# Second layer's end: row transposes on TensorE for two chunks, row one-hots on VectorE alone

## What was changed

For the last two of the four chunks the rows l_n come no longer from GpSimd but from TensorE, which turns lT (weight and bias already in it) back, eight 128x128 transposes a chunk, and from ScalarE, which copies the two banks to l_n. GpSimd's add of these two chunks' hidden state to x moves behind the making of the tile numbers (rtile2_made), and the engines that later write over that space wait for it. VectorE makes the row one-hots of all 16 token tiles in one instruction. GpSimd starts the attention values of the third chunk only when the last chunk's attention normalization is ready. ScalarE applies the last chunk's normalization ahead of the third chunk's router exponential. The store of l_rows waits for the copies.

```diff
--- before.py
+++ after.py
@@ -42,7 +42,7 @@
 NPROB = 4
 SUMMED_DVE = (KT0, KT0 - 2)
 NYG = 4
-NT_DVE = 11
+ROWS_POOL = TB - 2
 EPS = 1e-5
 RSQRT_SEED = float(0x5F3759DF)
 BIG = 1e30
@@ -373,8 +373,7 @@
         rl_exp = sem("rl_exp")
         rl_summed = sem("rl_summed")
         picks2_ready = sem("picks2_ready")
-        rrow2_ready = sem("rrow2_ready")
-        rowhot2_ready = sem("rowhot2_ready")
+        rtile2_made = sem("rtile2_made")
         hots2_ready = sem("hots2_ready")
         slots2_ready = sem("slots2_ready")
         gathered2 = [sem(f"gathered2_{i}") for i in range(NXG1)]
@@ -903,6 +902,15 @@
                                          start=(k == 0), stop=(k == KC - 1))
                 last.then_inc(unit_done, 1)
 
+            def turn_rows(c):
+
+                for i in range(2):
+                    bank = ring.take(pe, ("ln", c, i))
+                    for s in (2 * i, 2 * i + 1):
+                        for k in range(KC):
+                            last = pe.transpose(bank[:, (s % 2 * KC + k) * P:(s % 2 * KC + k + 1) * P], lT[:, k, s * P:(s + 1) * P], ident[:, :])
+                    last.then_inc(unit_done, 1)
+
             turn_first(0)
             pe.wait_ge(ctx_t_loaded, 16 * KC * B)
             pe.wait_ge(ctx_n_loaded, 16 * 2 * B)
@@ -946,8 +954,10 @@
             project_out(c)
             turn_routed(c - 1)
             router2(c - 1)
+            turn_rows(c - 1)
             turn_routed(c)
             router2(c)
+            turn_rows(c)
 
 
             pe.wait_ge(picks2_ready, 1)
@@ -956,7 +966,6 @@
             pe.matmul(bank[:, 0:NT * E], ones16[:, :], earlier[:, 0:NT, :].rearrange("p t e -> p (t e)"),
                       start=False, stop=True).then_inc(unit_done, 1)
             pe.wait_ge(hots2_ready, 1)
-            pe.wait_ge(rowhot2_ready, 1)
             slot_sources(("source", 1), NSLOT1)
 
             def expert_turn(e):
@@ -1087,7 +1096,11 @@
                 if c == TB - 1:
                     for e in range(NW):
                         load_expert(e)
-                sp.wait_ge(rows_made, c + 1)
+                if c < ROWS_POOL:
+                    sp.wait_ge(rows_made, c + 1)
+                else:
+                    for i in range(2):
+                        ring.wait_evacuated(sp, ("ln", c, i))
                 sp.dma_start(l_rows.rearrange("(s c p) d -> p s c d", s=B, c=TB)[:, :, c, :], l_n[:, :, :]).then_inc(l_stored, 16)
             loaded = NW
             for j in range(len(down_units)):
@@ -1209,18 +1222,15 @@
                 if n >= COMBINED_DVE + 2:
                     combine(pool, link, n - 2)
             for c in range(TB):
+                if c == TB - 2:
+                    wait_cd(pool, ("d", TB - 1, 1))
                 attend_values(pool, link, c, VALUES_POOL[c], value_prod, att_done_pool)
-                if c < TB - 2:
+                if c < ROWS_POOL:
                     scale_rows(c)
                     add_hidden(c)
-            for c in (TB - 2, TB - 1):
-                scale_rows(c)
+            pool.wait_ge(rtile2_made, 1)
+            for c in range(ROWS_POOL, TB):
                 add_hidden(c)
-            pool.wait_ge(rrow2_ready, 1)
-            for t in range(NT_DVE, NT):
-                for k in range(2):
-                    last = pool.tensor_scalar(rowhot[:, t, k, :], iota[:, :], rrow[:, t, k:k + 1], None, ALU.is_equal)
-            last.then_inc(rowhot2_ready, 1)
             pool.wait_ge(slots2_ready, 1)
             pool.wait_ge(l_stored, 16 * TB)
 
@@ -1460,7 +1470,7 @@
                 act.wait_ge(l_ready, c + 1)
                 if c:
                     ring.wait_done(act, ("lT", c - 1, KC - 1))
-                    act.wait_ge(rows_made, c)
+                    act.wait_ge(rows_made, min(c, ROWS_POOL))
                 for s in range(B):
                     last = act.activation(l_hat[:, s, :], hid[:, c % 2, s, :], ACT.Identity,
                                           bias=shift_l[:, c % 2, s:s + 1], scale=rstd_l[:, c % 2, s:s + 1])
@@ -1491,7 +1501,9 @@
 
             def routed_turned(c):
                 for k in range(KC):
-                    if c:
+                    if c > ROWS_POOL:
+                        ring.wait_done(act, ("ln", c - 1, 1))
+                    elif c:
                         ring.wait_done(act, ("rt", c - 1))
                     key = ("lT", c, k)
                     ring.wait_done(act, key)
@@ -1504,6 +1516,14 @@
                     act.wait_ge(rl_summed, c)
                 act.activation(rl[:, 1, :, :].rearrange("p s e -> p (s e)"), rl[:, 0, :, :].rearrange("p s e -> p (s e)"),
                                ACT.Exp).then_inc(rl_exp, 1)
+
+            def rows_copied(c):
+
+                act.wait_ge(l_stored, 16 * c)
+                for i in range(2):
+                    key = ("ln", c, i)
+                    ring.wait_done(act, key)
+                    act.activation(l_n[:, 2 * i:2 * i + 2, :].rearrange("p t d -> p (t d)"), ring.bank(key), ACT.Copy).then_inc(ring.evacuated(key), 1)
 
             def context_exp(i):
                 if i >= 2:
@@ -1572,10 +1592,12 @@
             attention_turned(c)
             apply_routed(c - 1)
             routed_turned(c - 1)
+            apply_routed(c)
             router2_exp(c - 1)
-            apply_routed(c)
+            rows_copied(c - 1)
             routed_turned(c)
             router2_exp(c)
+            rows_copied(c)
 
 
             def weights_high(e):
@@ -1599,6 +1621,7 @@
 
             weights_high(0)
             expert_turned(0)
+            act.wait_ge(x3_done, TB)
             for e in range(E):
 
                 if e >= 2:
@@ -1918,7 +1941,7 @@
 
             def one_hots(dst, n, places, tiles=NT):
 
-                return dve.tensor_tensor(dst.rearrange("p t k j -> p (t k) j"), bc(iota16[:, 0:n], 1, 2 * tiles),
+                return dve.tensor_tensor(dst[:, :, :, :].rearrange("p t k j -> p (t k) j"), bc(iota16[:, 0:n], 1, 2 * tiles),
                                          bc(places[:, 0:tiles, :].rearrange("p t k -> p (t k)"), 2, n), ALU.is_equal)
 
             def tile_onehots(n, tokens):
@@ -2244,15 +2267,15 @@
             link(dve.tensor_scalar(keep[:, :, :], rank[:, :, :], float(CAP1), None, ALU.is_lt))
             link(dve.tensor_copy(rank_i[:, :, :], rank[:, :, :]))
             link(dve.tensor_scalar(part_i[:, :, :], rank_i[:, :, :], P - 1, None, ALU.bitwise_and))
-            dve.tensor_copy(rrow[:, NT_DVE:NT, :], part_i[:, NT_DVE:NT, :]).then_inc(rrow2_ready, 1)
             link(dve.tensor_copy(rrow16[:, :, :], part_i[:, :, :]))
             link(dve.tensor_scalar(part_i[:, :, :], rank_i[:, :, :], P.bit_length() - 1, None, ALU.arith_shift_right))
             link(dve.tensor_copy(rtile[:, :, :], part_i[:, :, :]))
             link(dve.scalar_tensor_tensor(rtile[:, :, :], dest_f[:, :, :], float(RT1), rtile[:, :, :], ALU.mult, ALU.add))
 
             link(dve.scalar_tensor_tensor(rtile[:, :, :], keep[:, :, :], -1000.0, rtile[:, :, :], ALU.mult, ALU.add))
-            link(dve.tensor_scalar(rtile16[:, :, :], rtile[:, :, :], 1000.0, None, ALU.add))
-            one_hots(rowhot[:, 0:NT_DVE, :, :], P, rrow16, NT_DVE)
+            dve.tensor_scalar(rtile16[:, :, :], rtile[:, :, :], 1000.0, None, ALU.add).then_inc(rtile2_made, 1)
+            dve.wait_ge(rtile2_made, 1)
+            one_hots(rowhot, P, rrow16)
             tile_onehots(NSLOT1, signed16).then_inc(hots2_ready, 1)
             link(dve.tensor_tensor(weight2[:, :, :], weight2[:, :, :], keep[:, :, :], ALU.mult))
             ring.wait_done(dve, ("source", 1))
@@ -2302,6 +2325,7 @@
 
             weights_low(0)
             expert_turned(0)
+            dve.wait_ge(x3_done, TB)
             for e in range(E):
                 dve.wait_ge(w2_high, e + 1)
                 dve.tensor_tensor(w2_parts[:, e % 2, :, 1, :], w2[:, e % NW, :, :],
@@ -2324,7 +2348,6 @@
                         else:
                             last = dve.tensor_copy(y2[:, j % 3, :], ring.bank(key)[:, 0:D])
                         last.then_inc(ring.evacuated(key), 1)
-            dve.wait_ge(x3_done, TB)
             for t in range(NT):
                 dve.wait_ge(y_both_loaded[t], 16)
                 link(dve.scalar_tensor_tensor(x[:, t, :], y_both[:, t, 0, :], weight2[:, t, 0:1], x[:, t, :], ALU.mult, ALU.add))
```

## The computation

```python
hidden_after_attn = hidden_states + proj_out
ln2 = _layernorm(hidden_after_attn, ln2_weight, ln2_bias).reshape(-1, H_)
logits = ln2 @ router_weight.T
probs = jax.nn.softmax(logits, axis=-1)
top_p, top_i = jax.lax.top_k(probs, TOP_K)
...
pos = (jnp.cumsum(onehot, axis=0) * onehot).sum(-1) - 1
keep = pos < cap
buf = buf.at[exp_idx, pos_c].add(ln2[tok] * keep[:, None].astype(dtype))
h1 = jax.nn.gelu(jnp.einsum('ech,efh->ecf', buf, moe_w1))
h2 = jnp.einsum('ecf,ehf->ech', h1, moe_w2)
...
return hidden_after_attn + moe_out.reshape(S_, B_, H_)
```

## The kernel as it stood

| | before |
|---|---|
| time, median of 3 runs | 949.56 us (949.34 to 950.16) |
| the profiled execution | 943.81 us, span 942.1 us |
| TensorE busy (matmul) | 790.8 us, 84% |
| VectorE busy | 688.7 us, 73% |
| ScalarE busy | 438.9 us, 47% |
| GpSimd busy | 301.4 us, 32% |
| mean granted TensorE clock | 0.935 |
| chain that ended last | PE 57%, DVE 20%, ACT 9%, issue 7%, POOL 4%, DMA 3% |

### Profiler output for the unedited kernel

How to read it: one execution, slowest core, us unless ns; L and a number is a source line. 1 busy time by engine, 2 the same in 40 slices (tenths; PEclk the granted TensorE clock), 3 DMA queues, 4 the chain that set the end, 5 groups by cost and what they waited for, 6 DMA issues and landing times.

```text
span 942.1 us, 12961 instructions
## 1 busy us (share of the span) xinstructions
PE 790.8 (84%) x4098; PEld 545.3 (58%) x4098; DVE 688.7 (73%) x1883; ACT 438.9 (47%) x843; POOL 301.4 (32%) x319
## 2 busy tenths in 40 slices
PE   4999999899989999789985798899955419999990
PEld 2654674376437644477762565666734407888870
DVE  5879778887887678854546665768679976777866
ACT  2378257536743573223332426363523206777750
POOL 2000010021010001365526670424241563766730
PEclk9999999999999999989997999999978558999995
DMA  8000000000000000759976310000000501755618
GB/s 265 24 1 23 23 1 23 23 23 1 23 1 1 23 1 1 290 147 292 291 155 221 104 34 0 1 23 1 23 0 0 223 20 50 253 178 200 222 54 276
DMA packets 47794, 82.88 MB, mean 88 GB/s; under 512 B 5648, under 2 KB 36368, under 8 KB 47472
## 3 DMA queue, kind: packets, MB, share of 16 engines
q1 hardware_dynamic: 39664, 60.15, 18.6%
q0 software_dynamic: 7632, 20.85, 7.6%
q10 hardware_dynamic: 432, 1.05, 0.3%
HBM read 60.14 MB, written 21.89 MB: 87 GB/s over the span
## 4 chain that ended last, share of the span: by engine, by line
PE 57%; DVE 20%; ACT 9%; issue 7%; POOL 4%; DMA 3%; SPq 0%; DVEq 0%; ACTq 0%; POOLq 0%
PE acc_psum L616 8%; PE ring_psum L604 6%; PE ring_psum L572 5%; PE ring_psum L557 4%; PE ring_psum L982 3%; PE ring_psum L844 2%; PE ring_psum L782 2%; PE ring_psum L584 2%; PE ring_psum L1004 2%; PE ring_psum L794 2%; PE acc_psum L782 2%; PE ring_psum L863 2%; ACT h_parts L1612 2%; ACT h L1610 1%; DVE prod L2128 1%
## 5 line engine op out<-in xcount | busy, mean ns | idle before, releaser
L1744 DVE TENSOR_TENSOR psums<-psums,probs 128x1024 f32<-128x1024 f32 x80 | 97.9, 1224 | 17.8 <-ACT probs L1334 10.7
L1334 ACT ACTIVATE probs<-ring_psum,mbias,rkey 128x512 f32<-128x512 f32 x128 | 89.7, 778 | 31.9 <-issue 11.3
L616 PE MATMUL acc_psum<-probs,vals 128*64 128x512 f32 x384 | 96.3, 611 | 2.4 <-ACT probs L1334 2.4
L1158 POOL TENSOR_SCALAR rowhot<-iota,rrow 128x128 f16<-128x128 f32 x32 | 22.6, 724 | 194.8 <-DVE rtile L1835 194.8
L1246 POOL DMA_INDIRECT y_choices<-y,y_to x40 | 42.3, 1056 | 47.2 <-DVE y L2323 38.0
L1174 POOL DMA_INDIRECT xg<-h_rows,source x47 | 44.5, 946 | 36.3 <-PE ring_psum L774 32.2
L616 PEld LDWEIGHTS acc_psum<-probs,vals 128*64 128x64 f32 x384 | 24.0, 136 | 48.4 <-issue 41.9
L1334 ACT ACTIVATE probs<-ring_psum,lbias,rkey 128x512 f32<-128x512 f32 x64 | 44.4, 781 | 15.9 <-PE ring_psum L604 13.1
L982 PE MATMUL ring_psum<-eT_parts,w_parts 128*128 128x320 f32 x288 | 48.5, 324 | 3.6 <-issue 2.3
L1233 POOL DMA_INDIRECT xg<-l_rows,source x40 | 46.7, 1166 | 14.9 <-issue 9.4
L844 PE MATMUL ring_psum<-ctx_t,uT 128*128 128x512 f32 x100 | 47.8, 616 | 2.8 <-ACT uT L1412 1.6
(11 more groups left out here) (401 smaller groups left out, 1987.8 us busy)
## 6 DMA issues: line engine op xcount, KB each, us to landing
w<-in_w SPq DMA_DIRECT2D x32, 512.0 KB, 6.4
y_rows<-ysb SPq DMA_DIRECT2D x47, 128.0 KB, 4.1
ctx_in<-in_ctx SPq DMA_DIRECT2D x8, 512.0 KB, 3.9
e_gu<-in_e_gu SPq DMA_DIRECT2D x1, 4096.0 KB, 13.8
ctx_t<-in_ctxT SPq DMA_DIRECT2D x8, 512.0 KB, 5.5
ctx_n<-in_ctx SPq DMA_DIRECT2D x8, 512.0 KB, 5.6
y_choices<-zeros SPq DMA_DIRECT2D x1, 4096.0 KB, 16.8
y_both<-y_choices SPq DMA_DIRECT2D x16, 256.0 KB, 6.0
```

Of the source, the lines that this page charges most:

```text
L616: last = pe.matmul(acc_psum[h * DH0:(h + 1) * DH0, m % 2, :], vals[:, j, (2 * p + h) * DH0:(2 * p + h + 1) * DH0], probs[:, n % NPROB, h, ...
L1334: act.activation(probs[:, n % NPROB, h, :], ring.bank(key), ACT.Exp, bias=lbias[:, :] if j < TB else mbias[:, b, j - TB:j - TB + 1], scale ...
L1744: dve.tensor_tensor(dst, dst, src, ALU.add).then_inc(psums_added, 1)
```

## Measured

Faster: a run takes 1.0% less time than it did.

| | before | after |
|---|---|---|
| time, median | 949.45 us (4 runs) | 940.33 us (937.02 to 941.5, 4 runs) |
| ratio | 1 | 0.9899, 95% interval 0.9872 to 0.9926 |
| profiled execution, its span | 943.81 us, 942.1 us | 937.02 us, 935.3 us |
| VectorE busy | 688.7 us | 681.9 us |
| GpSimd busy | 301.4 us | 287.0 us |

What follows compares the result with a forecast made beforehand. The prediction took the kernel around the change as latency-bound, one chain through VectorE's small operations with short turns on TensorE and ScalarE. Gains of 2.4, 4.5 and 0.1 us sum to 7.0 off 949.56: 942.6 us, range 939 to 947.

Steps and rivals of the forecast that it cites:

- First step: At the last attention normalization: GpSimd's third-chunk values wait, freeing VectorE 3.4 us, with 1 us taken back; gain 2.4 us.
- Second step: Beside the last chunk's statistics: without GpSimd's scaling and adding, VectorE operations lose 4.1 and about 1.1 us; gain about 4.5 us.
- Third step: Wait for the slot product: one-hots on VectorE alone, one add probably between; gain about 0.1 us, bounds 1.8 gained, 2.9 lost.

## Looking back

### Why the prediction was right in direction and total, and where two terms were off

The prediction forecast 942.6 us (939 to 947) from 949.56; the kernel took 940.33, a ratio of 0.9899 (0.9872 to 0.9926). Between fixed instructions, in one profile of each kernel, the change brought 7.50 us where 7.0 were forecast; the medians differ by 9.1, and their interval holds both. That the total came so near is partly luck: the second term brought 2.29 us more than forecast and the third 2.06 us less.

**The main cause.** GpSimd's row scaling and adds no longer lie beside VectorE's normalization of the last chunk. Before the change, operations on four elements a partition took 2.20 and 2.27 us there, as long as the GpSimd operation beside them: a row scaling of 2.37 us, and then an add to x, not a row scaling as the prediction had it. After the change they took 0.16 us. The add, in the kernel before:

```profile
734.81 2.34 POOL L1204 TENSOR_TENSOR x_res<-x_res,hid 128x1024 f32<-128x1024 f32 x1
```

From the first add to the third chunk's hidden state to the last chunk's router maximum the kernel took 26.83 us before and 20.04 after. With rows and adds of both chunks given back to GpSimd, in place of TensorE's row turns and ScalarE's copies, and the rest of the change kept, it took 26.83 again. TensorE's clock does not explain this: with the third chunk's rows left out altogether the stretch took 19.94 us, with the last router product as slow as before the change, 3.56 us at a granted clock of 0.50.

The Trainium skill has the rule on the page "SBUF — State Buffer", section "Who interferes with whom": "A DVE instruction with two SBUF inputs contends with a GpSimd instruction that reads SBUF", and whichever comes first keeps the shared ports for its whole instruction. The trace agrees: VectorE's two-input operation of 2.20 us, begun 0.18 us behind GpSimd's, ended with it, while the aggregation of statistics, with one input, took 0.38 us with and without GpSimd beside it. But not every operation with one input was free: beside GpSimd's row scaling a TENSOR_SCALAR on 128x4 took 1.31 us, against 0.17 for the third chunk, and a COPY of 128x8 took 2.31, against 0.17 for the last chunk.

```profile
730.06 2.35 POOL L1198 TENSOR_TENSOR l_n<-l_hat,rows 128x1024 f32<-128x1024 f32 x1 [10.33 <-ACT l_hat L1465]
731.13 1.31 DVE L1630 TENSOR_SCALAR nwt<-mv_l 128x4 f32<-128x4 f32 x1
...
741.48 2.35 POOL L1198 TENSOR_TENSOR l_n<-l_hat,rows 128x1024 f32<-128x1024 f32 x1 [4.32 <-ACT l_hat L1465]
741.55 2.31 DVE L2168 COPY weight<-top 128x8 f32<-128x8 f32 x1
```

**First step, the delayed attention values: right, its exact size by luck.** It forecast 2.4 us of gain, 3.4 from freed VectorE operations and 1 given back where the delayed values lie beside the last chunk's scores. The stretch, from VectorE's statistics for the last attention normalization to the first add to the third chunk's hidden state, shortened by 2.43 us. Up to the first score product the gain was 4.00 us: 3.49 in the normalization, and 0.51 behind it, where TensorE's six transposes took 1.03 us at a granted clock of 0.79, against 1.55 at 0.50 before. Up to the last score product 1.59 us were given back, so two errors of some 0.5 us cancel. With GpSimd's wait ahead of these values alone taken out, the stretch went from 34.09 back to 36.25 us.

**Second step, the last chunk's statistics: mechanism right, size too small.** It forecast 4.5 us, from 5.2 us of freed VectorE operations, with TensorE's row turns as a small cost; the profile shows 6.79. The statistics themselves were ready 16.52 us into the stretch before and 11.23 after, 5.29 us earlier, and the last router product started 4.10 us earlier. Two things behind that start were left out. One is TensorE's granted clock: the product took 3.57 us at 0.50, the 1.2 GHz level, before, and 1.93 us at 1.00, the 2.4 GHz level, in the profile after. The other is 1.05 us behind the product: before, VectorE's operations of the third chunk's choice were stretched too, and it took the maximum 1.09 us after the product's end; after the change, 0.04 us. The kernel before, then the one after:

```profile
746.22 2.34 POOL L1204 TENSOR_TENSOR x_res<-x_res,hid 128x1024 f32<-128x1024 f32 x1
746.38 2.26 DVE L2173 TENSOR_TENSOR chosen<-pick 128x64 f16<-128x64 f32 x1
...
749.06 0.22 DVE L2150 TENSOR_REDUCE rm<-ring_psum 128x4 f32<-128x64 f32 x1
```

```profile
740.85 0.22 DVE L2173 TENSOR_REDUCE rm<-acc_psum 128x4 f32<-128x64 f32 x1 [2.23 <-PE acc_psum L901]
```

With GpSimd's wait ahead of the third chunk's values taken out, the product ran at the low level and the stretch's gain was 26.83 - 22.12 = 4.71 us, close to the forecast only because it holds the 1.05 us that were not in it. So 6.79 - 4.71, some 2 us of the profiled gain, came with the clock. In the changed kernel TensorE had row turns and transposes between the two router products, and the clock rose before the second one. But with these turns the product was slow in two of four profiles, and without them in all three: the turns seem to help, and what decides is open. How often the product ran fast in the executions that were timed but not profiled is not known.

**Third step, the one-hots: wrong in sign.** It assumed that one of GpSimd's two adds gets in between VectorE's one-hots, for a gain of 0.1 us, and bounded the term by 1.8 us gained and 2.9 lost. The 0.1 does not follow from its own terms: 4.7 us of row one-hots, 3.5 of tile one-hots and one add of 2.35 make 10.55 us against 10.1, a loss. And both adds got in, one at each tile operation: these took 3.90 and 3.78 us instead of 1.75 and 1.76. The slot product came 12.11 us behind the start of the row one-hots, against 10.15 before, so 1.96 us were lost. With the adds cut to one column of 256 it came after 7.95 us, and the kernel took 936.62 us, 0.9876 of before (0.9849 to 0.9904). The row one-hots themselves cost less than forecast, 4.43 us against 4.7.

**ScalarE's new order**, which the prediction counted with the second step, is worth 1.30 us: with the old order back, the last router product started 5.77 us after the end of the third chunk's, against 4.47 with the new order at the same granted clock of 0.50. The row turns cost about as much in the same place, 1.36 us: without the third chunk's turns it was 3.11 us.

GpSimd's freed stretches thus brought 2.43 and 6.79 us, the second with the clock's share in it. In the one-hots, making all rows on VectorE brought 10.15 - 7.95 = 2.20 us, and the adds moved beside them took 4.16.

### What to carry to other kernels

Where VectorE runs a chain of tiny operations, look at what GpSimd does beside it: a row whose time is that of the GpSimd row beside it, and not that of its own few elements, is a wait, though the page counts it as busy. Move the GpSimd work to a place where VectorE is idle; that VectorE's operation has one input is not enough, as a COPY of 0.17 us took 2.31 here. Moved beside VectorE's long operations on the chain, the work cost nearly its full length: 4.16 us for two adds that took 2.34 us each before. When a stretch with work on TensorE gets shorter by more than the work that was moved, read the granted clock of that stretch before crediting the move.

### What the runs showed of the hardware that was not expected

GpSimd and VectorE took turns rather than one of them running dry. VectorE issued the row one-hots and the first tile one-hot with no wait between them, and GpSimd's add still got in between: the first add spanned 6.58 us, from just behind the start of the row one-hots to 756.59, and the tile operation behind it was long.

```profile
750.01 6.58 POOL L1217 TENSOR_TENSOR x_res<-x_res,hid 128x1024 f32<-128x1024 f32 x1 [31.69 <-DVE rtile L2276]
```

In the kernel before, one of GpSimd's short one-hot operations lay across the same two VectorE operations, it seems without getting in. It took 4.78 us, where the first of its kind, begun with VectorE's one-hots still to come, took 0.60, and VectorE's tile one-hot kept its 1.75.

```profile
758.89 4.78 POOL L1222 TENSOR_SCALAR rowhot<-iota,rrow 128x128 f16<-128x128 f32 x1
```

Why the one gets in and the other does not is open.
